# Gated linear attention and channel mix on eight cores: the scan of tiles 1 to 14 taken head by head instead of chunk by chunk

## The chip, the cores and the metric

The kernel runs on one Trainium2 chip (trn2) with 8 cores. Each core computes one of the 8 sequences of the batch and exchanges nothing with the others. The metric is the device time in microseconds of the slowest core, the median of several executions.

## The reference

One layer, for x of shape 8 x 4096 x 1024, in float32:

```python
# attention: 4 heads, key width 256 and value width 512 a head
q = heads(x @ Wq, DK) * scale; k = heads(x @ Wk, DK); v = heads(x @ Wv, DV)
gk = heads(log_sigmoid(x @ gk_w1 @ gk_w2 + gk_b2) / 16, DK)
S = S * exp(g_t)[..., None] + k_t[..., None] * v_t[..., None, :]      # for every token t
o_t = einsum('bhk,bhkv->bhv', q_t, S)
o = o * rsqrt(mean(o * o) + 1e-5) * g_norm_w * silu(x @ Wg)
x = layernorm(x + o @ Wo)
# channel mix, with x_prev the token before
xr = mu_r * x + (1 - mu_r) * x_prev;  xk = mu_k * x + (1 - mu_k) * x_prev
x = layernorm(x + sigmoid(xr @ W_r) * (square(relu(xk @ W_k)) @ W_v))
```

The recurrence over S is what ties the tokens together: a chunk of tokens needs the state that the chunk before it left.

## The kernel before

The 4096 tokens of a core are 16 tiles of 256 tokens (`NT = 16`, `LAST = 15`), and a tile is two chunks c of 128 tokens. The scan is done chunk by chunk in matrix form. For each pair (c, h) of chunk and head, called a slot here (eight in a tile, numbered 0 to 7 in the order in which they are taken):

- `scan_out` on TensorE: the masked scores of the chunk times V (line 567), then the two halves of the queries times the state SB (line 573), into the one bank OB. The second part waits at line 570 for `vsb` of the chunk before, that is, until both casts that write this head's SB are done. The first part waits until the gate of the slot before has read OB.
- `scan_state` on TensorE: keys times values, two products (line 587) into the banks DB.
- VectorE: `state` adds the two products to the float32 state U with its decay EAC (line 1129, twice), `gate` multiplies the output by its norm factor RSD and the silu GR into OG (line 1146), `state_cast` writes the decayed state as bfloat16 into SB (line 1138, twice).
- ScalarE: `square_o` squares the output and sums it (line 883), which GpSimd turns into RSD (lines 403 and 406), for which the gate waits.

Ahead of each slot's scan_out TensorE projects a part of the next tile: values in slots 0 to 3 (line 513), keys in 4 and 5, queries in 6 and 7 (line 533), and behind it the silu gate's input of the next slot (`g_unit`, line 513). These results leave PSUM through a ring of four banks, so a unit waits for the reader of the unit four places before it. `scores` makes the scores of all four heads of a chunk (line 555) and `mask` masks them into PM (line 1107); both stand in the slot with `h == 0`. In slots 1 and 2 VectorE also does `cumulate` of the next tile's decays (line 1064, two scans a slot), between gate and state_cast. After the square of slot 3 ScalarE does `exps` of the next tile: five exponentials and two table loads in all before the silu of slot 4.

Every engine runs its own list in the written order. The order of the pairs comes from `slots(i)`, which TensorE, ScalarE, VectorE and GpSimd all go through; `g_order` is the order in which the six blocks of GR are given out, and `og_order`, derived from `slots`, that of the three buffers OG, each holding two heads of a chunk. SP's queue stores each such half and then loads and transposes KF into KT for the next tile. Tiles 1 to 14 run in the loop at line 704; tile 0 has an order of its own, and tile 15 is woven together with the first output product. Behind the scan follow 16 tiles of output product and channel mix, which the change doesn't touch.

Of the kernel before, what the change touches and what calls it, by code (L numbers as in the profile page):

```python
# [13 lines left out]
NT = L // T  # L14
LAST = NT - 1
# [68 lines left out]
def build_program():  # L84
    table = Table()
    build(table, False)
    return build(table, True)


def build(tb_, known):  # L90
# [25 lines left out]
    with ExitStack() as ES:  # L116
# [97 lines left out]
        def slots(i):  # L214

            if i == 0:
                return [(0, 0), (0, 1), (1, 0), (0, 2), (1, 1), (0, 3), (1, 2), (1, 3)]
            return [(c, h) for c in range(2) for h in range(4)]

        g_order = []  # L220
        for h in range(4):
            g_order += [(0, 0, h), (0, 1, h)]
        g_order += [(i, c, h) for i in range(1, NT) for c in range(2) for h in range(4)]
        g_block = {key: n for n, key in enumerate(g_order)}
        scan_order = [(i, c, h) for i in range(NT) for c, h in slots(i)]
        scan_at = {key: n for n, key in enumerate(scan_order)}
        gate_before = {}
# [144 lines left out]
        def _(g):  # L372
# [74 lines left out]
            for i in range(NT):  # L447
                for n, (c, h) in enumerate(slots(i)):
                    gate_stat(i, c, h)
                    if i == LAST and n == 4:  # L450
                        norm_stat("y", 0, 0)
                    if n == 1 and 1 <= i and i + 2 < NT:
                        load_xt(i + 2)
                    if n == 3 and 2 <= i <= 11:
                        if i >= 3:
                            g.wait_ge(*at("cv", i - 3))
                        g.dma_start(out=conv[i - 2][0], in_=conv[i - 2][1]).then_inc(*landed("cv", i - 2))
# [15 lines left out]
        def _(t):  # L473
# [211 lines left out]
            for n, (c, h) in enumerate(slots(0)):  # L685
                scan_out(0, c, h)
                scan_state(0, c, h)
                for unit in woven.get(n, []):
                    if unit[0] == "q":
                        q_unit(1, unit[1])  # L690
                    elif unit[0] == "g":
                        g_unit(0, unit[1], unit[2])
                    elif unit[0] == "z":
                        z_product(2)
                    else:
                        g_unit(1, 0, 0)
# [695 lines left out]
```

## Time and profile before

| what | value |
|---|---|
| time, median of 3 runs | 1440.0 us (1439.02 to 1440.31) |
| the profiled execution's own time | 1440.9 us |
| its span, slowest core (core 6) | 1439.0 us; cores from 1434.8 |
| TensorE busy | 1401.1 us, 97% of the span |
| VectorE busy | 873.5 us, 61% |
| ScalarE busy | 618.0 us, 43% |
| GpSimd busy | 234.5 us, 16% |
| mean granted clock of TensorE, by core | 0.995 to 0.997 |

PE is TensorE, PEld its weight loads, DVE VectorE, ACT ScalarE, POOL GpSimd, SP the SyncE with its DMA queue. The table sums over the whole program; the scan tiles lie between about 106 and 847 us. A busy TensorE is not TensorE at its peak: matmuls overlap, so that a matmul's record lasts longer than the distance to the next one's start.

### The profile page before, as it was taken

What the parts mean: (1) busy time and instruction counts of PE and PEld (TensorE: products, weight loads), DVE (VectorE), ACT (ScalarE), POOL (GpSimd) and SP (SyncE); (2) the same over time, 40 slices, a digit from 0 to 9 for tenths busy, and PEclk for the clock granted to TensorE, in tenths of its full rate; (3) what the DMA queues carried; (4) which work ended last, traced back from release to release, by engine and by line L of the source; (5) the groups of instructions that cost most, each with busy time, mean ns of one, the idle gap of its engine ahead of it and who ended that gap; (6) DMA issues with size and microseconds to landing.
All of it is one profiled execution on the core that took longest, in us unless ns stands there. A gap on an engine that the chain in (4) does not pass through costs nothing.

```text
span 1439.0 us, 25786 instructions; the slowest of 8 cores (1434.8 to 1439.0 us)
## 1 busy us (share of the span) xinstructions
PE 1401.1 (97%) x8320; PEld 789.3 (55%) x8320; DVE 873.5 (61%) x1432; ACT 618.0 (43%) x978; POOL 234.5 (16%) x649
## 2 busy tenths in 40 slices
PE   5999999999999999999999999999999999999996
PEld 2655565565565565566556554555555555555553
DVE  2476676667666666667667674655555555565554
ACT  2536446455455554554644623333333333333332
POOL 2011111111111111111111112222222122222211
PEclk9999999999999999999999999999999999999998
DMA  9972133234134134144112198254555445444411
GB/s 148 172 125 45 45 67 69 43 67 74 37 67 82 30 67 81 31 67 82 38 31 52 47 240 250 64 116 121 101 129 115 110 106 106 105 103 103 103 45 59
DMA packets 157831, 127.39 MB, mean 89 GB/s; under 512 B 135235, under 2 KB 135491, under 8 KB 154374
## 3 DMA queue, kind: packets, MB, share of 16 engines
q1 hardware_dynamic: 151798, 94.16, 27.4%
q0 software_dynamic: 5904, 31.59, 13.9%
q8 instruction: 71, 1.16, 0.3%
q14 instruction: 58, 0.48, 0.1%
HBM read 90.73 MB, written 44.04 MB: 94 GB/s over the span
## 4 chain that ended last, share of the span: by engine, by line
PE 95%; DMA 2%; issue 1%; DVE 1%; ACT 1%; POOL 0%; DVEq 0%; ACTq 0%; POOLq 0%
PE PS L513 30%; PE PS L533 16%; PE PS L597 15%; PE PS L787 8%; PE PS L800 8%; PE PS L813 7%; PE PS L573 4%; PE PS L587 4%; PE PS L567 2%; DMA WV<-wv 2%; PE PS L503 1%; PE PS L555 1%; PE PS L489 0%; DVE U L1129 0%; ACT F L853 0%
## 5 line engine op out<-in xcount | busy, mean ns | idle before, releaser
L1129 DVE SCALAR_TENSOR_TENSOR U<-U,EAC,PS 128x512 f32<-128x512 f32 x240 | 168.6, 744 | 127.1 <-PE PS L587 127.1
L513 PE MATMUL PS<-WG,XB 128*128 128x512 bf16 x1024 | 241.7, 379 | 0.0
L513 PE MATMUL PS<-WV,XB 128*128 128x512 bf16 x992 | 227.9, 381 | 3.2 <-DMA WV<-wv 1.3
L597 PE MATMUL PS<-WO,OT 128*128 128x512 bf16 x1024 | 225.7, 380 | 2.4 <-DVE WO L1154 2.4
L597 PEld LDWEIGHTS PS<-WO,OT 128*128 128x128 bf16 x1024 | 100.2, 98 | 123.7 <-issue 3.9
L513 PEld LDWEIGHTS PS<-WG,XB 128*128 128x128 bf16 x1024 | 99.1, 98 | 119.8 <-issue 3.0
L513 PEld LDWEIGHTS PS<-WV,XB 128*128 128x128 bf16 x992 | 96.3, 98 | 117.4 <-issue 8.6
L883 ACT ACTIVATE OG<-PS 128x512 bf16<-128x512 f32 x128 | 76.3, 596 | 169.4 <-PE PS L573 162.4
L403 POOL TENSOR_SCALAR MSQ<-SSQ 128x1 f32<-128x1 f32 x128 | 24.4, 190 | 745.5 <-ACT OG L883 745.4
L873 ACT ACTIVATE GR<-PS 128x512 bf16<-128x512 f32 x128 | 76.3, 597 | 138.0 <-PE PS L513 135.5
L1146 DVE SCALAR_TENSOR_TENSOR OG<-PS,RSD,GR 128x512 bf16<-128x512 f32 x128 | 96.0, 750 | 59.3 <-POOL RSD L406 56.8
L533 PE MATMUL PS<-XB,WK 128*128 128x256 bf16 x1024 | 118.8, 273 | 0.7 <-ACT V L866 0.7
L533 PE MATMUL PS<-XB,WQ 128*128 128x256 bf16 x1024 | 117.2, 273 | 0.0
L787 PE MATMUL PS<-XK,WKK 128*128 128x256 bf16 x1024 | 114.4, 273 | 0.0
L866 ACT CAST V<-PS 128x512 bf16<-128x512 f32 x128 | 74.4, 586 | 91.3 <-PE PS L513 89.1
L800 PE MATMUL PS<-WR,XR 128*128 128x512 bf16 x512 | 113.1, 379 | 0.0
L813 PE MATMUL PS<-WF,HH 128*128 128x512 bf16 x512 | 113.1, 379 | 0.0
L533 PEld LDWEIGHTS PS<-XB,WQ 128*128 128x128 bf16 x1024 | 100.1, 98 | 17.7
L533 PEld LDWEIGHTS PS<-XB,WK 128*128 128x128 bf16 x1024 | 99.5, 98 | 18.4 <-issue 1.1
L787 PEld LDWEIGHTS PS<-XK,WKK 128*128 128x128 bf16 x1024 | 100.1, 98 | 15.1 <-issue 0.4
L1138 DVE TENSOR_SCALAR SB<-U,EAC 128x512 bf16<-128x512 f32 x248 | 107.7, 476 | 0.0
L998 ACT ACTIVATE RS<-XY 128x1024 f32<-128x1024 f32 x31 | 32.8, 1057 | 158.6 <-DVE XY L1262 139.1
(108 smaller groups left out, 1587.3 us busy)
## 6 DMA issues: line engine op xcount, KB each, us to landing
og<-OG SPq DMA_DIRECT2D x64, 256.0 KB, 2.8
XY<-x SPq DMA_DIRECT2D x16, 1024.0 KB, 6.2
out<-XY SPq DMA_DIRECT2D x31, 512.0 KB, 3.3
XB<-xt POOLq DMA_DIRECT2D x16, 512.0 KB, 5.9
WG<-wg POOLq DMA_DIRECT2D x4, 1024.0 KB, 71.8
wobf<-wo POOLq DMA_DIRECT2D x4, 1024.0 KB, 10.8
WO<-wobf SPq DMA_DIRECT2D x2, 2048.0 KB, 13.6
WV<-wv POOLq DMA_DIRECT2D x3, 1024.0 KB, 28.8
```

The lines of the kernel that those rows point to most:

```text
L513: mm = t.matmul(bank(b), XB[i % 3][:, k * 256 + c * 128:k * 256 + c * 128 + 128], W[:, g * 4096 + k * 512:g * 4096 + (k + 1) * 512], start ...
L533: mm = t.matmul(bank(b, e * 256, e * 256 + 256), W[:, m * 1024 + k * 128:m * 1024 + (k + 1) * 128], XB[i % 3][:, k * 256:(k + 1) * 256], s ...
L597: mm = t.matmul(PS[:, b * 512 + n * 512:b * 512 + (n + 1) * 512], OT[j % 2][:, k * 256 + c * 128:k * 256 + c * 128 + 128], WO[:, n * 8192 ...
L787: mm = t.matmul(PS[:, b * 512 + e * 256:b * 512 + (e + 1) * 256], WKK[:, m * 1024 + k * 128:m * 1024 + (k + 1) * 128], XK[j % 2][:, k * 25 ...
L800: mm = t.matmul(PS[:, b * 512 + n * 512:b * 512 + (n + 1) * 512], XR[j % 2][:, k * 256 + c * 128:k * 256 + c * 128 + 128], WR[:, n * 4096 ...
L813: mm = t.matmul(PS[:, b * 512 + n * 512:b * 512 + (n + 1) * 512], HH[j % 2][:, k * 256 + c * 128:k * 256 + c * 128 + 128], WF[:, n * 4096 ...
L866: a.copy(V[i % 2][:, c * 2048 + g * 512:c * 2048 + (g + 1) * 512], bank(place.get(("v", i, c, g), 0))).then_inc(*did("av", i, c, g))
L873: a.activation(gr(i, c, h), bank(place.get(("g", i, c, h), 0)), AF.Silu).then_inc(*did("ag", i, c, h))
L883: a.activation(og(i, c, h), bank(place.get(("o", i, c, h), 0)), AF.Square, accum_out=SSQ[:, k:k + 1]).then_inc(*did("asq", i, c, h))
L1129: v.scalar_tensor_tensor(us, us, EAC[pi % 3][:, m * 2 + pc:m * 2 + pc + 1], bank(DB[e]), ALU.mult, ALU.add).then_inc(*did("vst", i, c, h, e))
L1138: v.tensor_scalar(SB[:, m * 512:(m + 1) * 512], U[:, m * 512:(m + 1) * 512], EAC[i % 3][:, m * 2 + c:m * 2 + c + 1], None, ALU.mult).then_ ...
L1146: v.scalar_tensor_tensor(og(i, c, h), bank(place.get(("o", i, c, h), 0)), RSD[:, k:k + 1], gr(i, c, h), ALU.mult, ALU.mult).then_inc(*did( ...
```

## The change

Tiles 1 to 14 take their pairs in the order (0,0), (1,0), (0,1), (1,1), (0,2), (1,2), (0,3), (1,3), instead of all heads of chunk 0 and then all heads of chunk 1. Tiles 0 and 15 keep their orders. The blocks of GR follow the same order. What each slot number does beside its pair (projections, scans, exponentials, loads) is tied to the number and stays.

```diff
--- before.py
+++ after.py
@@ -215,12 +215,14 @@
 
             if i == 0:
                 return [(0, 0), (0, 1), (1, 0), (0, 2), (1, 1), (0, 3), (1, 2), (1, 3)]
+            if i < LAST:
+                return [(c, h) for h in range(4) for c in range(2)]
             return [(c, h) for c in range(2) for h in range(4)]
 
         g_order = []
         for h in range(4):
             g_order += [(0, 0, h), (0, 1, h)]
-        g_order += [(i, c, h) for i in range(1, NT) for c in range(2) for h in range(4)]
+        g_order += [(i, c, h) for i in range(1, NT) for c, h in slots(i)]
         g_block = {key: n for n, key in enumerate(g_order)}
         scan_order = [(i, c, h) for i in range(NT) for c, h in slots(i)]
         scan_at = {key: n for n, key in enumerate(scan_order)}
```

Two lines more stand above everything else, so a line of before has a number higher by two in the changed kernel.

TensorE, tile 1, slots 1 and 2, before (PM_66 holds the masked scores of chunk 0, PM_67 those of chunk 1; V_52 and KT_58 are values and transposed keys of this tile, XB_61 the input of the next):

```order
L513 MATMUL PS<-WG,XB_60 128x512 x8
L513 MATMUL PS<-WV,XB_61 128x512 x16
L567 MATMUL PS<-V_52,PM_66 128x512
L573 MATMUL PS<-SB,QF_56 128x512 x2
L587 MATMUL PS<-V_52,KT_58 128x512 x2
```

The same place now:

```order
L515 MATMUL PS<-WG,XB_60 128x512 x8
L515 MATMUL PS<-WV,XB_61 128x512 x8
L557 MATMUL PS<-QF_56,KF_57 128x128 x8
L515 MATMUL PS<-WV,XB_61 128x512 x8
L569 MATMUL PS<-V_52,PM_67 128x512
L575 MATMUL PS<-SB,QF_56 128x512 x2
L589 MATMUL PS<-V_52,KT_58 128x512 x2
```

The scores of chunk 1 have come in between the two value units of slot 1, and the output product there is chunk 1's, which reads the SB of the slot before.

VectorE, the end of slot 1 to slot 4 of tile 2, before (EAC_75 holds the decays of tile 1, EAC_76 those of tile 2; U<-U,EAC,PS is a state update with the decay of the chunk before, SB<-U,EAC a cast, OG a gate, F_49<-RST,F_48 the cumulative scans, KF a key product, PM_67 the mask of chunk 1):

```order
L1138 TENSOR_SCALAR SB<-U,EAC_76 128x512 x2
L1129 SCALAR_TENSOR_TENSOR U<-U,EAC_75,PS 128x512 x2
L1146 SCALAR_TENSOR_TENSOR OG_63<-PS,RSD,GR 128x512
L1064 SCALAR_TENSOR_TENSOR F_49<-RST,F_48 128x512 x2
L1138 TENSOR_SCALAR SB<-U,EAC_76 128x512 x2
L1129 SCALAR_TENSOR_TENSOR U<-U,EAC_75,PS 128x512 x2
L1146 SCALAR_TENSOR_TENSOR OG_63<-PS,RSD,GR 128x512
L1138 TENSOR_SCALAR SB<-U,EAC_76 128x512 x2
L1082 TENSOR_TENSOR KF_57<-PS,F_48 128x2x2x128
L1107 TENSOR_TENSOR PM_67<-PS,MASK 128x512
L1082 TENSOR_TENSOR KF_57<-PS,F_48 128x2x2x128
L1129 SCALAR_TENSOR_TENSOR U<-U,EAC_76,PS 128x512 x2
```

The same place now:

```order
L1140 TENSOR_SCALAR SB<-U,EAC_76 128x512 x2
L1131 SCALAR_TENSOR_TENSOR U<-U,EAC_75,PS 128x512 x2
L1148 SCALAR_TENSOR_TENSOR OG_65<-PS,RSD,GR 128x512
L1066 SCALAR_TENSOR_TENSOR F_49<-RST,F_48 128x512 x2
L1140 TENSOR_SCALAR SB<-U,EAC_76 128x512 x2
L1131 SCALAR_TENSOR_TENSOR U<-U,EAC_76,PS 128x512 x2
L1148 SCALAR_TENSOR_TENSOR OG_63<-PS,RSD,GR 128x512
L1140 TENSOR_SCALAR SB<-U,EAC_76 128x512 x2
L1084 TENSOR_TENSOR KF_57<-PS,F_48 128x2x2x128 x2
L1131 SCALAR_TENSOR_TENSOR U<-U,EAC_75,PS 128x512 x2
```

VectorE's list has the same kinds of instructions in slots 2 and 3, scans before the casts included; but slot 3 now belongs to chunk 1 of the head of slot 2 (its update takes EAC_76, the decay of its own tile), and the mask has left the two key products of slot 4.

## Rows read from the trace of the kernel before

**Rows 1.** The page: the chain that ended last, and the stores of gated halves.

```profile
PE 95%; DMA 2%; issue 1%; DVE 1%; ACT 1%; POOL 0%; DVEq 0%; ACTq 0%; POOLq 0%
...
og<-OG SPq DMA_DIRECT2D x64, 256.0 KB, 2.8
```

**Rows 2.** Windows: stretch, length, busy of PE, PEld, DVE, ACT, POOL; clock, DMA.

```profile
318.10:370.98 52.88, 52.77 (x330) 30.52 (x328) 35.06 (x55) 27.86 (x47) 7.03 (x18) 1.00 0.30 61
...
861.50:864.00 2.50, 2.50 (x8) 0.86 (x6) 0.00 (x0) 0.22 (x1) 0.00 (x0) 0.54 1.05 308
```

**Rows 3.** Timelines of TensorE and VectorE, slots 2 and 3: start, duration, engine, instruction.

```profile
335.81 0.38 PE L567 MATMUL PS<-V,PM 128*128 128x512 bf16 x1
...
342.07 0.38 PE L567 MATMUL PS<-V,PM 128*128 128x512 bf16 x1
342.28 0.60 PE L573 MATMUL PS<-SB,QF 128*128 128x512 bf16 x2
...
337.01 1.40 DVE L1129 SCALAR_TENSOR_TENSOR U<-U,EAC,PS 128x512 f32<-128x512 f32 x2 [0.82 <-PE PS L587]
338.69 0.75 DVE L1146 SCALAR_TENSOR_TENSOR OG<-PS,RSD,GR 128x512 bf16<-128x512 f32 x1 [0.28 <-POOL RSD L406]
339.36 2.33 DVE L1064 TENSOR_TENSOR_SCAN F<-RST,F 128x512 f32<-128x512 bf16 x2
341.61 0.86 DVE L1138 TENSOR_SCALAR SB<-U,EAC 128x512 bf16<-128x512 f32 x2
```

**Rows 4.** The same two engines in tile 14, end of slot 2 and slot 3.

```profile
817.39 0.85 DVE L1138 TENSOR_SCALAR SB<-U,EAC 128x512 bf16<-128x512 f32 x2
...
818.08 0.59 PE L573 MATMUL PS<-SB,QF 128*128 128x512 bf16 x2
```

**Rows 5.** The end of tile 0, all engines.

```profile
101.51 0.87 DVE L1138 TENSOR_SCALAR SB<-U,EAC 128x512 bf16<-128x512 f32 x2
...
101.95 0.38 PE L567 MATMUL PS<-V,PM 128*128 128x512 bf16 x1
...
102.53 0.59 PE L573 MATMUL PS<-SB,QF 128*128 128x512 bf16 x2 [0.20 <-DVE SB L1138]
```

**Rows 6.** Casts of slots 0 and 4, and the starts that read SB one slot later.

```profile
326.83 0.88 DVE L1138 TENSOR_SCALAR SB<-U,EAC 128x512 bf16<-128x512 f32 x2
...
353.64 0.87 DVE L1138 TENSOR_SCALAR SB<-U,EAC 128x512 bf16<-128x512 f32 x2
...
329.77 0.59 PE L573 MATMUL PS<-SB,QF 128*128 128x512 bf16 x2
...
355.35 0.59 PE L573 MATMUL PS<-SB,QF 128*128 128x512 bf16 x2
```

**Rows 7.** Slot 0: the scores on TensorE, what follows them, and the mask.

```profile
320.28 0.61 PE L555 MATMUL PS<-QF,KF 128*128 128x128 bf16 x8
320.72 0.73 PE L503 MATMUL PS<-ZB,GW 128*128 128x256 bf16 x4
...
321.06 0.69 DVE L1107 TENSOR_TENSOR PM<-PS,MASK 128x512 bf16<-128x512 f32 x1 [1.34 <-PE PS L555]
```

**Rows 8.** ScalarE's silu of slot 4, and TensorE's first key unit of slot 5.

```profile
350.50 0.60 ACT L873 ACTIVATE GR<-PS 128x512 bf16<-128x512 f32 x1
...
351.64 3.66 PE L533 MATMUL PS<-XB,WK 128*128 128x256 bf16 x32
```

**Rows 9.** Slot 4: the mask on VectorE, the second key unit and the output product.

```profile
348.01 0.68 DVE L1107 TENSOR_TENSOR PM<-PS,MASK 128x512 bf16<-128x512 f32 x1
...
347.07 1.91 PE L533 MATMUL PS<-XB,WK 128*128 128x256 bf16 x16
348.84 0.38 PE L567 MATMUL PS<-V,PM 128*128 128x512 bf16 x1
```

**Rows 10.** Tile 15: eight matmuls behind the long wait, and eight of the kind later.

```profile
859.59 2.81 PE L597 MATMUL PS<-WO,OT 128*128 128x512 bf16 x8 [2.40 <-DVE WO L1154]
...
865.81 1.89 PE L597 MATMUL PS<-WO,OT 128*128 128x512 bf16 x8
```

## The prediction

> **What bounds the kernel now.** The chain that ended last comes first: it lies on TensorE for 95% of the span [rows 1]. So a change pays or costs only where TensorE stops, or stops less. Next the windows: in the profile's tile of 318.10 to 370.98 us (one scan tile, period 52.9 us) TensorE is busy for 52.77 of 52.88 us at a granted clock of 1.00 [rows 2]. There is nothing to gain in the scan tiles; the question is which wait the new order makes late. I read that from the timelines of one tile, engine by engine, and call a pair (chunk c, head h) a slot, numbered 0 to 7 in the order in which the tile takes them.
>
> **What the change moves.** No instruction is added or taken away. Four things move in each of tiles 1 to 14:
>
> 1. The distance between (0,h) and (1,h) falls from four slots to one. The output product of (1,h) reads SB, which VectorE's casts of (0,h) write (line 570 waits for them), so each odd slot now waits for the casts of the slot just before it. From (1,h) to (0,h) of the next tile the distance grows from four slots to seven.
> 2. The score products of chunk 1 and their mask go from slot 4 to slot 1.
> 3. With the scores gone from slot 4, TensorE reaches slot 5 sooner after slot 3, while ScalarE's work in between (the exponentials, line 851 on) keeps its length.
> 4. The stores of gated halves alternate between chunks, and a half is complete after slots 2, 3, 6 and 7 instead of 1, 3, 5 and 7.
>
> **The casts, slot by slot.** All times are those of one tile of before. In slot 2, TensorE's output product starts at 335.81 and that of slot 3 at 342.07, its part that reads SB at 342.28. VectorE's chain in slot 2 is: two state updates from 337.01, the gate at 338.69 (after 0.28 us of waiting for GpSimd's RSD), the two cumulative scans at 339.36 (2.33 us together), and only then the casts from 341.61, which end at 341.61 + 0.86 = 342.47 [rows 3]. The scans stand between gate and cast, and that is what makes this slot the critical one. Both times hang on TensorE's slot 2 and keep their distance when the slots shift. Near the end of the scan it is the same: in tile 14 the casts end at 817.39 + 0.85 = 818.24, and the reading product starts at 818.08 [rows 4]. Over the 14 tiles the casts end 0.16 to 0.19 us after the start that TensorE now has; the rows shown are the first kind and the last.
>
> How long from a cast's end to TensorE's start? One place of before has just this wait, at the end of tile 0: the casts end at 101.51 + 0.87 = 102.38, the waiting product starts at 102.53, which is 0.15 us later. It also shows how the loss counts: the product in front of it started at 101.95, and without a wait the next one follows 0.21 us behind (342.07 to 342.28), so here 0.37 us were lost though the table calls only 0.20 of it idle [rows 3, 5]. In the new order slot 3 therefore starts reading SB at 342.47 + 0.15 = 342.62 instead of 342.28 (both moved alike): a loss of 0.34 in this tile, 0.31 in tile 14; I take 0.33. Behind the waiting product on TensorE stand the state product, the next gate projection and all the rest, and nothing later in the tile has slack to give it back, since TensorE is never short of work there. **14 tiles by 0.33 us: +4.6 us.**
>
> Slot 0 to 1: the casts end at 327.71 and are wanted at 329.77, or at 330.21 with the scores in front: hidden with 2 us to spare. Slot 6 to 7 has neither scans nor a late ScalarE and is like it. Slot 4 to 5: the casts end at 354.51 and are wanted at 355.35, 0.84 us to spare [rows 6], but this margin shrinks, as the third move says.
>
> **The scores and the mask.** The eight score products take 320.72 - 320.28 = 0.44 us of TensorE, in either slot. In slot 0 the mask starts 0.78 us after the scores and ends at 321.75, 1.47 us after their start; that is 1.03 us after the scores are through, and 1.18 with the 0.15 us of handover [rows 5, 7]. In slot 1 a projection unit of eight matmuls, 0.215 us apart and so 1.7 us long, stands between scores and output product, and VectorE is free from 327.71, about when these scores start [rows 6]. So the mask is hidden there, with 0.5 us to spare. What is taken away: in slot 4 the mask ran from 348.01 to 348.69, behind a key product on VectorE, and the output product started at 348.84; the sixteen key matmuls before it, begun at 347.07, need 1.75 us (32 of the kind lie between 351.64 and 355.35 less 0.21), which gives 348.82 [rows 6, 8, 9]. That is 0.02 us a tile: **-0.3 us**.
>
> **ScalarE between slots 3 and 5.** ScalarE starts the exponentials right after slot 3's square and works without a gap until the silu of slot 4, from 350.50 to 351.10; that silu frees the PSUM bank into which TensorE starts the next key unit at 351.64 [rows 8]. Slot 3 moves later by 0.44 us against slot 5, and ScalarE with it: 351.54. With the 0.15 us of the handover (measured for VectorE only; zero below, 0.15 above) TensorE could start at 351.69: 0.05 us late. Bounds 0 and 0.15; I take 0.05, 14 times: **+0.7 us**. By the same shift slot 4's gate and casts come 0.44 later: the margin of slot 5 becomes 0.84 - 0.44 - 0.15 + 0.05 = 0.30 us, so still hidden.
>
> **Stores and loads.** A buffer OG is used again three slots or more after its half is complete, which is over 18 us at a slot's 6.3 us (335.81 to 342.07); a store lands in 2.8 us [rows 1, 3]. The transposes of KF on SP's queue stand behind the second store of a tile, which still follows slot 3, and wait for the key products of slots 4 and 5 as before. They cost nothing; if the cover were gone, ScalarE's square would wait first.
>
> **The sum** is 4.6 + 0.7 - 0.3 = +5.0 us. The profiled execution took 1440.9 us (span 1439.0), which gives 1445.9; it lies 0.9 above the median of the three runs, 1440.0, so I predict **1445.0 us**.
>
> **Rivals.**
>
> *The wait is half covered.* If only what the tables call idle counted (0.33 less the 0.17 us by which a matmul's record outlasts the start of its successor), the casts cost 14 x 0.16 = 2.2 us and the time is 1440.0 + 2.2 + 0.4 = 1442.6. The start times in tile 0 speak against it. Chance 0.09.
>
> *Not slower: slot 2's casts come in time.* It takes 0.33 us less on the way from slot 2's output product to the casts. The only give on VectorE is the 0.28 us of waiting for RSD before the gate, and it would need all of it and the 0.17 us of handover. Nothing in the order frees that path: ScalarE's square and GpSimd's two operations keep their neighbours in slot 2. If it did, the rest is +0.4, and 1440.4. It decides from 0.33 us on; below that it gives 1.4 us back for each 0.1. Chance 0.07, most of it for what the trace does not show.
>
> *Slot 5 waits as well.* If slot 4's gate came more than 0.30 us later than reckoned (GpSimd, ScalarE), each further 0.1 us costs 1.4 us; with 0.3 us beyond the margin it is 1445.0 + 4.2 = 1449.2. Chance 0.07.
>
> *The clock falls.* In tile 15 TensorE waits 2.40 us in one piece; behind it the granted clock is 0.54 over 861.50 to 864.00, near the lower level of 1.2 GHz, and eight matmuls take 2.81 us in place of 1.89 [rows 2, 10]. If the new stall did this in each of 14 tiles, at 0.92 us each, it were 1445.0 + 12.9 = 1457.9. Chance 0.03. The tile of before has small stops of its own at the full clock, so a third of a microsecond should not do it.
> The Trainium skill ("TensorE: Matmul & The Clock Gate", section "A second HAM failure mode: psum-queue depth-cycling") says that short, frequent idling between groups of matmuls can itself make the clock oscillate between its two levels. By that rule this rival would be the likely one. The granted clock of 1.00 in the tile shown speaks against the rule here.
>
> **How the numbers follow.** The forecast has 0.74; its own range is 1443.3 to 1446.7 (0.05 to 0.15 us of ScalarE's wait, 0.29 to 0.36 us of the casts', and whether tile 15's slow stretch falls as before). Half covered 0.09, not slower 0.07, slot 5 0.07, clock 0.03. Eight in ten: 1442.0 to 1448.0, which takes in the half-covered case and leaves out the not-slower one, the clock and most of slot 5. A difference below 0.2%, 2.9 us, can't be told from none on this kernel. Slower by more: 0.74 + 0.07 + 0.03 and a little of the half-covered case, 0.86; within: 0.11; faster: 0.03.
>
> **What the changed profile would show.** In the table of waits TensorE's product that reads SB waits for VectorE's casts about 15 times, some 0.17 us each by the table, and no longer once; the start to start from the output product's first matmul to that one is 0.55 us in slot 3 and 0.21 us in slots 1, 5 and 7; the period of a tile is 53.2 us instead of 52.9; the first key unit of slot 5 waits a few hundredths for ScalarE. Wrong would be: waits in slot 5 too, a granted clock below 1.00 in tiles 1 to 14, or casts of slot 2 that end before TensorE wants them.

## The result, and the profile after

| | before | after |
|---|---|---|
| median, 6 runs each | 1439.9 us (1439.02 to 1440.31) | 1444.75 us (from 1444.08) |
| profiled execution | 1440.9 us | 1444.3 us |
| spans of its 8 cores | 1434.8 to 1439.0 us | 1439.8 to 1442.4 us |
| granted clock, by core | 0.995 to 0.997 | 0.995 to 0.997 |

The changed kernel is slower by 4.8 us: ratio 1.0036 [1.0023, 1.0048]. The forecast was 1445.0 (1442.0 to 1448.0). One of after's runs took 1509.25 us, with four cores at a lower clock (0.94 to 0.97), as happens to any kernel here; the ratio leaves it out, and the median of the other five is 1444.66 us.

The chain that ended last, on the page, is where the new cost first has a name. Shares are of the span, by engine and then by line:

```profile
PE 90%; DVE 4%; issue 2%; DMA 2%; POOL 1%; ACT 1%; DVEq 0%; POOLq 0%; ACTq 0%
PE PS L515 25%; PE PS L535 16%; PE PS L599 15%; PE PS L789 8%; PE PS L802 8%; PE PS L815 7%; PE PS L575 4%; PE PS L589 3%; DVE F L1066 2%; PE PS L569 2%; DMA WV<-wv 2%; PE PS L505 1%; PE PS L557 1%; DVE SB L1140 1%; ACT OG L885 1%
```

VectorE's share went from 1% to 4% [rows 1], and two of its lines stand in the chain by name: the scans (line 1066) and the casts (line 1140). A share of the chain isn't a loss, since TensorE was busy through most of the time that the chain spends on VectorE. The loss is what TensorE waits for. Its table of waits, core 1 (line waiting <- what it waited for: us in all, times, longest):

```profile
PE PS L575 <- DVE SB L1140: 2.6, 15, 0.2
PE PS L599 <- DVE WO L1156: 2.4, 1, 2.4
```

Before, the first of these was a single wait, the one in tile 0 [rows 5]. Now there are 15: that one, and one in each of tiles 1 to 14. The windows of two scan tiles (stretch, length, busy of PE, PEld, DVE, ACT, POOL, clock, DMA):

```profile
318.20:371.44 53.24, 52.96 (x330) 30.41 (x328) 35.17 (x56) 27.76 (x48) 7.05 (x18) 1.00 0.30 60
371.44:424.68 53.24, 52.96 (x330) 30.40 (x328) 34.87 (x56) 27.76 (x48) 7.06 (x18) 1.00 0.29 60
```

A tile is 53.24 us long, against 52.87 from the same instruction to the same one a tile later before (a hundredth less than the window of [rows 2]). So 0.37 us a tile, and 14 of them are 5.2 us. The granted clock of these stretches is 1.00, the upper level of 2.4 GHz. Now slots 2 to 5 of that tile. First TensorE (start, duration, engine, instruction, idle before and its releaser):

```profile
335.90 0.38 PE L569 MATMUL PS<-V,PM 128*128 128x512 bf16 x1
336.12 0.59 PE L575 MATMUL PS<-SB,QF 128*128 128x512 bf16 x2
...
342.16 0.38 PE L569 MATMUL PS<-V,PM 128*128 128x512 bf16 x1
342.71 0.59 PE L575 MATMUL PS<-SB,QF 128*128 128x512 bf16 x2 [0.17 <-DVE SB L1140]
343.14 0.59 PE L589 MATMUL PS<-V,KT 128*128 128x512 bf16 x2
...
345.30 3.66 PE L535 MATMUL PS<-XB,WK 128*128 128x256 bf16 x32
348.79 0.38 PE L569 MATMUL PS<-V,PM 128*128 128x512 bf16 x1
...
349.87 1.89 PE L515 MATMUL PS<-WG,XB 128*128 128x512 bf16 x8
351.67 3.65 PE L535 MATMUL PS<-XB,WK 128*128 128x256 bf16 x32
355.38 0.59 PE L575 MATMUL PS<-SB,QF 128*128 128x512 bf16 x2
```

and VectorE, with the mask of slot 1 at the top:

```profile
328.26 0.69 DVE L1109 TENSOR_TENSOR PM<-PS,MASK 128x512 bf16<-128x512 f32 x1 [0.90 <-PE PS L557]
...
339.46 2.33 DVE L1066 TENSOR_TENSOR_SCAN F<-RST,F 128x512 f32<-128x512 bf16 x2
341.70 0.86 DVE L1140 TENSOR_SCALAR SB<-U,EAC 128x512 bf16<-128x512 f32 x2
...
354.06 0.87 DVE L1140 TENSOR_SCALAR SB<-U,EAC 128x512 bf16<-128x512 f32 x2
```

How to read them. In slot 2 the second part of the output product starts 0.22 us behind the first (336.12 - 335.90). In slot 3 it starts 0.55 behind (342.71 - 342.16), because the casts end at 341.70 + 0.86 = 342.56. The loss is the difference of the starts, 0.33 us, although the row says 0.17: the row counts from the end of the record before, and a matmul's record outlasts the start of its successor. In slot 5 the casts end at 354.93 and the reader starts at 355.38; less the handover of 0.15 (342.56 to 342.71 here) the margin is 0.30 us.

ScalarE's silu of slot 4, on which the key unit of slot 5 waits for its bank:

```profile
350.93 0.60 ACT L875 ACTIVATE GR<-PS 128x512 bf16<-128x512 f32 x1
```

It ends at 351.53, and the key unit starts at 351.67.

### The profile page after: what moved, and what is told of

The parts are those of the page before. It is cut to its first block, busy times and chain, and to the rows that moved or that the text cites. A ratio compares the mean times of both kernels' runs of the same rounds, so it can differ in the third digit from the quotient of the medians.

```text
span 1442.4 us, 25786 instructions; the slowest of 8 cores (1439.8 to 1442.4 us)
## 1 busy us (share of the span) xinstructions
PE 1402.3 (97%) x8320; PEld 787.0 (55%) x8320; DVE 874.0 (61%) x1432; ACT 616.7 (43%) x978; POOL 237.0 (16%) x649
## 4 chain that ended last, share of the span: by engine, by line
PE 90%; DVE 4%; issue 2%; DMA 2%; POOL 1%; ACT 1%; DVEq 0%; POOLq 0%; ACTq 0%
PE PS L515 25%; PE PS L535 16%; PE PS L599 15%; PE PS L789 8%; PE PS L802 8%; PE PS L815 7%; PE PS L575 4%; PE PS L589 3%; DVE F L1066 2%; PE PS L569 2%; DMA WV<-wv 2%; PE PS L505 1%; PE PS L557 1%; DVE SB L1140 1%; ACT OG L885 1%
```

## The experiments

The theory is that of the prediction: (a) VectorE's scans stand between gate and casts in slot 2, so slot 3 waits, with all of its delay in start times going into the tile; (b) ScalarE, which gets its square later against slot 5, frees a PSUM bank 0.07 us late; and the mask's gain in slot 4 takes 0.03 us off; nothing else. The rivals in the tests were that only the idle time of the tables counts, that the place of the scores has the greater part, and that any order with a head's chunks near each other loses. Each time is compared with runs of the kernel before on the same chip. "Tile" is the period of a scan tile, 52.87 us in before and 53.24 us in after. "Old order" is that of before.

| run | order | also changed | ratio | tile, us |
|---|---|---|---|---|
| e1_casts_first | changed | casts before scans | 1.0007 [0.9998, 1.0017] | 52.91 |
| e2_old_casts_first | old | casts before scans | 0.9994 [0.9985, 1.0003] | 52.87 |
| e3_scores_early | old | scores and mask in slot 1 | 1.0003 [0.9994, 1.0013] | 52.91 |
| e4_one_more_scan | changed | a third scan in slot 2 | 1.0142 [1.0127, 1.0157] | 54.35 |
| e5_distance_two | two heads by two | | 1.0080 [1.0066, 1.0093] | 53.60 |
| e6_casts_and_silu_first | changed | as e1, silu before exponentials | 1.0001 [0.9992, 1.0010] | 52.84 |
| e10_changed_again | changed | nothing | 1.0042 [1.0030, 1.0055] | 53.24 |
| e9_old_slot0 | old | slot 0 of TensorE rearranged | 0.9964 [0.9952, 0.9976] | 52.47 |
| e7_new_all | changed | e6 and e9 | 0.9960 [0.9947, 0.9973] | 52.44 |
| e11_changed_early_load | changed | one load of tile 15 earlier | 1.0031 [1.0019, 1.0043] | 53.24 |
| e12_new_all_early_load | changed | e7 and e11 | 0.9956 [0.9944, 0.9969] | 52.44 |
| e13_old_slot0_early_load | old | e9 and e11 | 0.9960 [0.9947, 0.9974] | 52.47 |

**The casts before the scans.**

```diff
+                    state_cast(i, c, h)
                     if n in (1, 2):
                         cumulate(...)
-                    state_cast(i, c, h)
```

> The changed order, but in slots 1 and 2 VectorE makes the two casts before the two cumulative scans. Theory (the whole start-to-start delay of 0.33 us in slot 3 counts, 14 times 4.6 us, and the rest is ScalarE's 0.07 us less the mask's 0.02): the wait of slot 3 is gone, the time is 1444.8 - 4.6 = 1440.2 us, within 0.2% of before. Rival (only the table's idle of 0.17 us counts, and the rest of the loss comes from elsewhere in the new order): 1444.8 - 2.4 = 1442.4 us. Rival (the loss has nothing to do with the casts): 1444.8 us.

VectorE and TensorE in the same tile as above, core 2:

```profile
337.39 0.75 DVE L1148 SCALAR_TENSOR_TENSOR OG<-PS,RSD,GR 128x512 bf16<-128x512 f32 x1 [0.28 <-POOL RSD L408]
338.06 0.87 DVE L1140 TENSOR_SCALAR SB<-U,EAC 128x512 bf16<-128x512 f32 x2
338.85 2.33 DVE L1066 TENSOR_TENSOR_SCAN F<-RST,F 128x512 f32<-128x512 bf16 x2
...
340.77 0.38 PE L569 MATMUL PS<-V,PM 128*128 128x512 bf16 x1
340.98 0.59 PE L575 MATMUL PS<-SB,QF 128*128 128x512 bf16 x2
...
348.15 1.89 PE L515 MATMUL PS<-WG,XB 128*128 128x512 bf16 x8
349.95 3.65 PE L535 MATMUL PS<-XB,WK 128*128 128x256 bf16 x32
```

The same work in another order on one engine, and the wait is gone: the casts end at 338.93, two microseconds before they are wanted, and the start to start in slot 3 is 0.21. The tile falls from 53.24 to 52.91, by all of the 0.33 us, not by the 0.17 of the waits table. The 0.04 us that are left above the 52.87 of before are point (b) less the mask's gain: from the gate unit to the key unit of slot 5 it takes 349.95 - 348.15 = 1.80 us, as in after. The medians of this run (1442.2 to 1441.2 us) agree, but by themselves they would not rule out that only the idle time counts, which has 1.0017 at the end of the interval; the tile does.

> The order of before, with the casts before the scans in slots 1 and 2. Theory: in the order of before nobody waits for these casts within three slots, so nothing changes: 1439.9 us. Rival (casts first is a gain by itself, whatever the order, for instance because it frees VectorE's path to the next slot): 1435 to 1437 us, and then the run with the new order says nothing about the distance.

The same edit in the old order moves the tile by nothing. So e1 took away a wait that the new order had made; it didn't bring in a gain of its own.

**The scores alone.** The old order, with `if h == 0` around scores and mask made `if n < 2: scores(i, n)`, so that chunk 1's are made in slot 1:

> The order of before, only the scores and the mask of chunk 1 go from slot 4 to slot 1. Theory: no wait for casts; the first key unit of slot 5 starts 0.07 us late behind ScalarE's silu and slot 4's output product 0.02 us earlier: 14 times 0.05 makes +0.7 us, 1440.6 us, and the profile shows 1.80 us instead of 1.73 from the gate unit to the key unit of slot 5. Rival (the moved scores and mask carry the loss): 1443 to 1445 us.

TensorE, slot 5, core 4:

```profile
350.14 1.89 PE L513 MATMUL PS<-WG,XB 128*128 128x512 bf16 x8
351.94 3.65 PE L533 MATMUL PS<-XB,WK 128*128 128x256 bf16 x32
```

Again 1.80 us, where before had 1.72: its gate unit, below, starts at 349.92, and the key unit at 351.64 [rows 8].

```profile
349.92 1.89 PE L513 MATMUL PS<-WG,XB 128*128 128x512 bf16 x8
```

With no change to the order of the heads the tile is 52.91, the same 0.04 us over before as e1. So the small part comes from the place of the scores, and the large one from the distance of the chunks.

**One scan more.** The changed kernel, with a third cumulative scan of 512 columns in slot 2, ahead of the casts; its output is one that this tile makes anyway, and ScalarE's exponentials wait for it:

```diff
                         cumulate(...)
+                    if n == 2:
+                        v.wait_ge(*at("vcs", nxt, 2))
+                        v.tensor_tensor_scan(F2[:, 1024:1536], RST[:, :], F1[:, 1024:1536], 0.0, ...)
                     state_cast(i, c, h)
```

> The changed kernel with one scan more in slot 2, ahead of the casts (it writes what is there already; ScalarE's exponentials wait for it too). Theory (VectorE's chain to the casts is what ends last in slot 3): each of 14 tiles grows by the whole scan, 1.17 us start to start and up to 0.1 us for the wait ahead of it: +16.4 to +17.8 us, 1461.2 to 1462.6 us. Rival (half covered): growth of about 1.0 us a tile, 1459 us or less. Rival (another wait binds): below +5 us.

VectorE and TensorE in tile 6, core 5:

```profile
400.89 1.20 DVE L1204 TENSOR_TENSOR_SCAN F<-RST,F 128x512 f32<-128x512 bf16 x1
402.01 0.86 DVE L1142 TENSOR_SCALAR SB<-U,EAC 128x512 bf16<-128x512 f32 x2
...
401.24 0.38 PE L569 MATMUL PS<-V,PM 128*128 128x512 bf16 x1
403.01 0.59 PE L575 MATMUL PS<-SB,QF 128*128 128x512 bf16 x2 [1.39 <-DVE SB L1142]
```

The scan's record is 1.20 us, but the casts start 1.12 behind it. The output product of slot 4 starts 6.63 us behind that of slot 3 in after, and 7.74 here in twelve of the 14 tiles, 1.11 more. In the tile shown it is 7.85, because its gate waited 0.39 us for RSD instead of 0.28; in one other it is 8.11, for a reason left open. TensorE pays one for one for what VectorE does between gate and casts: there is no slack left in that place. That is 14 x 1.11 = 15.5 us and 0.5 more from the two longer tiles, and with after's 5.2 it is 21.2; the medians differ by 20.9 (1462.1 to 1441.2). The expectation had 1.17 us or more a tile, so the scan's share was set a little high.

**Chunks two slots apart.** The order (0,0) (0,1) (1,0) (1,1) (0,2) (0,3) (1,2) (1,3):

> The changed kernel with the order (0,0) (0,1) (1,0) (1,1) (0,2) (0,3) (1,2) (1,3) in tiles 1 to 14: chunk 1 of a head comes two slots after chunk 0; scores and mask of chunk 1 stand in slot 2. Theory (it is the distance of one slot that makes the scans stand in the way): no wait for casts anywhere, since slot 3 reads what slot 1 cast; left is ScalarE's 0.07 us in slot 5: 1.0005 times before, about +0.7 us. Rival (any order that shortens the distance costs the same): 1.0035. Rival (scans of slot 2 and the mask now in the same slot delay the output product of slot 2): then the product of slot 2 waits for the mask, some tenths of a us a tile.

This was to be free by my theory, and is the slowest order of all. TensorE's waits, and VectorE and TensorE at the start of slot 2 in one tile:

```profile
PE PS L569 <- DVE PM L1109: 7.3, 14, 0.5
```

```profile
441.18 2.33 DVE L1066 TENSOR_TENSOR_SCAN F<-RST,F 128x512 f32<-128x512 bf16 x2
443.43 0.86 DVE L1140 TENSOR_SCALAR SB<-U,EAC 128x512 bf16<-128x512 f32 x2
444.20 0.68 DVE L1109 TENSOR_TENSOR PM<-PS,MASK 128x512 bf16<-128x512 f32 x1
...
442.18 0.61 PE L557 MATMUL PS<-QF,KF 128*128 128x128 bf16 x8
445.04 0.38 PE L569 MATMUL PS<-V,PM 128*128 128x512 bf16 x1 [0.52 <-DVE PM L1109]
```

No wait for casts is left. Instead chunk 1's scores now fall in slot 2, and their mask on VectorE stands behind slot 1's scans and casts: the scores are through at about 442.6, but the mask starts only at 444.20 and ends at 444.88. The output product is 0.69 us late by the distance of slots 1 and 2 (7.39 against 6.70), and the tile is 0.73 longer than before, which is 0.69 with (b)'s 0.07 less the mask's 0.03. The changed order escapes this, since its mask in slot 1 has only slot 0's work ahead of it. Here it is slot 1's pair of scans that stands in the way, in the changed order slot 2's. This cause is read from the trace; no run of this order with its scans moved was made. Of the 11.4 us between the medians (1451.2 to 1439.8) the tiles explain 10.2; the slowest core also has the wait that the next run is about.

**The silu before the exponentials.** e1, and on ScalarE in slot 3 `silu` of slot 4 before `exps`:

> The changed kernel with casts before scans (e1) and with ScalarE's silu of slot 4 ahead of the exponentials. Theory: the distance from slot 4 to slot 5 falls from 6.37 to 6.30 us and the tile from 52.91 to 52.84 us, 0.03 us less than before's 52.87 because the mask has left slot 4: 0.9997 to 1.0002 times before. Rival (the exponentials, later by about 1.2 us, delay key product or gate of slot 4): 6.37 us or more from slot 4 to 5.

TensorE, slot 5:

```profile
347.98 1.89 PE L515 MATMUL PS<-WG,XB 128*128 128x512 bf16 x8
349.70 3.66 PE L535 MATMUL PS<-XB,WK 128*128 128x256 bf16 x32
```

1.72 us, as in before: part (b) is ScalarE's lateness. The tile is 52.84, which is the mask's 0.03 under before. With both waits gone the changed order costs nothing and gains nothing that can be measured.

**The changed kernel once more**, to have a second ratio, and to see a core that waits for something new:

> The changed kernel once more, unaltered, on the chip of the kernels timed with it, so that they can be held against it as well as against before. Expected: 1.0035 times before. In its profile a tile lasts 53.24 us, and the cores are looked through for the wait of tile 15's first output product for its transposed load, which e1 showed on some cores and the changed kernel did not.

Waits and the place in TensorE's timeline, core 6:

```profile
PE PS L599 <- DMA OT<-og: 2.2, 1, 2.2
```

```profile
855.56 1.89 PE L599 MATMUL PS<-WO,OT 128*128 128x512 bf16 x8 [2.17 <-DMA OT<-og]
```

On 3 of the 8 cores, the slowest among them (1446.0 us), the first output product of tile 0, which is woven into tile 15, waits 1.7 to 2.2 us for the transposed load of its gated output. The kernel before had this on none of its cores, nor had the first profile of after. What it queues behind is seen on SP in e1, where core 2 waited 2.00 us (start, time in the queue, engine):

```profile
824.38 15.56 SPq L270 DMA_TRANSPOSE KT<-KF  x4
840.20 6.07 SPq L286 DMA_TRANSPOSE OT<-og  x1
```

The four key transposes of tile 15 take 15.6 us of this queue, while 4 MB of WO are being loaded. On the slowest core of before:

```profile
825.71 13.47 SPq L268 DMA_TRANSPOSE KT<-KF  x4
839.44 6.27 SPq L284 DMA_TRANSPOSE OT<-og  x1
```

On the other cores of before they took 10.8 to 13.8 us, on those of after 11.8 to 14.5. The new order doesn't start them later: the first one starts 22.80 to 22.82 us ahead of the output product on the eight cores of before, and 22.85 to 22.86 on those of after. What starts 0.4 us later is only the load of WO in front of them (25.9 us ahead of the product instead of 26.3). The margin is thin in both: on one core of before the transposed load ended 2.29 us ahead of the product with no wait, and where TensorE did wait, the product started 2.2 to 3.2 us behind the load's end. Over the profiled cores of all runs that have this load in its old place, a wait of 0.2 to 2.2 us stands on 2 of 24 with the scores in slot 4 and on 17 of 64 with them earlier. That is a leaning, not a proof: chance isn't excluded, and no run here shows how the order would bring it about. The test is to take the load out of the way:

```diff
                 key_transposes(i + 1, 0)
+                if i == NT - 2:
+                    s.wait_ge(*at("vk", i + 1, 3))
+                    load_gated(0)
                 key_transposes(i + 1, 1)
-                if i == NT - 2:
-                    load_gated(0)
```

> The changed kernel; only SP's queue in tile 14 differs: the transposed load of tile 0's gated outputs stands ahead of the second pair of key transposes instead of behind it. Theory (the wait of tile 15's first output product for this load, seen on 3 of 8 cores of the changed kernel's second profile and on none of before's, is real and lies on SP's queue): the wait is gone on all cores, the tiles still last 53.24 us, and the time is 1.0035 to 1.0040 times before instead of 1.0042. Rival (the load lands late because the DMA engines are full, not because it is issued late): the wait stays on some cores. Rival (the second pair of key transposes now comes too late for tile 15): a new wait at the state product of slot 2 of tile 15.

SP's queue and TensorE's first product, as above:

```profile
829.19 7.33 SPq L270 DMA_TRANSPOSE KT<-KF  x2
836.83 10.85 SPq L286 DMA_TRANSPOSE OT<-og  x1
847.78 2.54 SPq L270 DMA_TRANSPOSE KT<-KF  x2
...
852.04 1.89 PE L600 MATMUL PS<-WO,OT 128*128 128x512 bf16 x8
```

No core waits for it now, here or in e12 and e13 (0 of 24). So the wait hangs on this load's place in SP's queue. The tile keeps its 53.24, and the ratio is 1.0031 against e10's 1.0042, a little below the 1.0035 expected; the intervals overlap, so what this wait costs the median, up to about 1 us, stays open.

**Slot 0.** The tile of before has a stop of its own at the start: behind the scores at 320.28 and the first two gate products at 320.72 [rows 7] the next value unit starts at 321.57, 0.85 us later, where gate products need 0.44. TensorE's row of before:

```profile
321.57 1.89 PE L513 MATMUL PS<-WV,XB 128*128 128x512 bf16 x8
```

In the old order I put that value unit before the second pair of gate products, on TensorE and in ScalarE's copies:

```diff
                     if h == 0:
                         scores(i, c)
+                    if n < 4:
+                        v_unit(nxt, n // 2, 2 * (n % 2) + 1)
                     if n == 0:
                         for p in range(2, 4):
                             gate_product(...)
-                    if n < 4:
-                        v_unit(nxt, n // 2, 2 * (n % 2) + 1)
```

> The order of before; in slot 0 the second value unit is made ahead of the second pair of gate products, and ScalarE copies it out ahead of their exponentials. In before, TensorE starts the last gate product and the second value unit of slot 0 some 0.25 us late in each tile, behind ScalarE's table load and exponentials. Theory: this goes, 14 times 0.25 makes -3.5 us, 0.9976 times before. Rival (the wait moves to the gate products or to slot 1's units): no change.

TensorE, start of a tile, core 7:

```profile
369.70 0.61 PE L555 MATMUL PS<-QF,KF 128*128 128x128 bf16 x8
370.14 1.89 PE L513 MATMUL PS<-WV,XB 128*128 128x512 bf16 x8
371.87 0.60 PE L503 MATMUL PS<-ZB,GW 128*128 128x256 bf16 x4
372.31 0.38 PE L567 MATMUL PS<-V,PM 128*128 128x512 bf16 x1
```

Now each starts when its predecessor is through: 0.44 us behind the scores, 1.73 behind the value unit, 0.44 behind the gate products. The gain is 0.40 us a tile, as 0.85 - 0.44 = 0.41 has it. I had expected 0.25, from the idle time in the table: the mistake that the prediction had avoided for the casts. Tile 1 has no such stop (TensorE goes from 109.40 to 109.84 there), and one tile gains 0.68, since its stop in before was 0.28 longer: 5.5 us by the tiles, 5.0 by the medians (1439.8 to 1434.8).

**All together.** e7 has the changed order with the casts and the silu first and slot 0 rearranged; e12 and e13 add the early load to e7 and to e9.

> The changed order with three things undone that TensorE waits for in a tile: casts before scans in slots 1 and 2 (0.33 us), ScalarE's silu of slot 4 ahead of the exponentials (0.07), and in slot 0 the second value unit ahead of the second pair of gate products (0.25). Theory: the tile lasts 52.6 us, the time is 0.9975 to 0.9980 times before, like the old order with the last of the three alone; the head by head order then costs nothing and brings nothing. Rival (silu first delays the exponentials by over 1 us and with them key product, state update or gate of slot 4): a new wait in slot 5, 0.2 us or more a tile.

> The head by head order with casts first, silu first and slot 0's second value unit first (as in e7), and with the early load of e11. Theory: tiles of 52.44 us as in e7 and no wait for the load: 0.9955 to 0.9960 times before. Rival: as e7, 0.9960, with waits for the load on one or two cores.

> The order of before with slot 0's second value unit first (as in e9), and the early load of e11. Theory: tiles of 52.47 us as in e9: 0.9958 to 0.9964 times before, not to be told from the head by head order of e12, whose tile is 0.03 us shorter (0.4 us in all).

The medians are 1434.9, 1433.6 and 1434.1 us, against 1439.8 of before. All beat both kernels, by slot 0, and e7 goes below its expected 0.9975 for the same reason as e9. Between the orders nothing can be told: 1433.6 and 1434.1 differ by less than the intervals, as the tiles (52.44 and 52.47) say they should, 0.03 us by 14 being 0.4 us.

## Why the prediction was right, and where it missed

- **The casts' wait, +0.33 us in 14 tiles**: right in place, count and size. The start to start is 0.55 in slot 3, the handover 0.15 as in tile 0 [rows 5], and e1 takes away just 0.33 a tile. That starts count and not idle time was the choice on which the sum stood. The half-covered rival would have a tile of 53.07 (52.87 + 0.16 + 0.04); it is 53.24.
- **ScalarE, +0.05**: the mechanism is shown by e3 (there without the new order) and e6 (gone with the silu first). The size is 1.80 - 1.72, 0.07 to 0.08, so 1.0 us in all where 0.7 stood. The handover was taken rightly, 0.15 predicted and 0.14 measured (351.53 to 351.67). The shift was not: the silu ended 0.54 us ahead of the key unit's start in before (351.10 to 351.64), and 0.06 ahead of where that start would be without the wait now (351.53, against 349.87 + 1.72 = 351.59), so it moved by 0.48 where the scores' 0.44 was reckoned. The mask's gain moves slot 5 forward too, and that was left out here.
- **Slot 4's mask, -0.02**: in after 32 key matmuls lie between 345.30 and the output product at 348.79, 3.49 us with no wait for the mask. The tile's sum asks for -0.03: 0.33 + 0.07 - 0.03 = 0.37.
- **The mask in slot 1**: hidden. It ends at 328.95, its reader starts 0.69 us later, 0.54 beyond the handover; 0.5 was predicted.
- **Slot 5**: its margin is 0.30 us, the number predicted.
- **The clock**: 1.00 in the scan tiles of after. The rule of the Trainium skill ("TensorE: Matmul & The Clock Gate", "A second HAM failure mode: psum-queue depth-cycling") would have made it swing, and doesn't show here; nor does it in e4, where stops of 1.3 us by the record in each tile (18.4 us in 14) left the granted clock of the scan tiles at 1.00. The dip behind the 2.40 us wait of tile 15 is there before and after.
- **Stores and loads, "they cost nothing"**: for the buffers OG and the transposes of KF this holds, as no wait for either is in the table. The step didn't follow SP's queue to what stands behind them at the end of tile 14, the load of the first gated output, for which TensorE waits up to 2.2 us on some cores of some executions. The profile of after has no such wait, so it has no part in the 0.37 us of a tile; whether the new order makes it likelier isn't shown.
- **Two numbers beside the sum**: the rival "not slower" asks for 0.17 us of handover, where the prediction's own reading has 0.15, and the forecast's range begins at 0.05 us for ScalarE though its bound was zero. Neither enters the sum.
- **The sum**: +5.0 predicted, 14 x 0.37 = 5.2 by the tiles, 4.8 by the medians [3.3 to 6.9 from the ratio's interval]. The span of the slowest core alone would have said 3.4 (1439.0 to 1442.4): the slowest is a different core in each, and the medians of the two dies (1437.0 and 1436.7 before, 1442.1 and 1441.0 after) say 4.7.

## What to carry to other kernels

When a change brings a producer and its reader nearer, look in the slot with the most work queued between them on the producer's engine: here two scans of 2.33 us stood ahead of two casts of 0.86 that another engine was waiting for, and putting the casts first cost nothing. Price a wait on a pipelined engine by the distance of the starts against the same distance without a wait, never by the idle time of a table. And follow each queue to what stands last in it at the end of a phase: here one load was in time on some cores and 2 us late on others with the same code, and an earlier place in the queue ended that.

## What was not expected of the hardware

- The waits repeat to 0.01 us in all 14 tiles, so that differences of 0.03 us a tile can be read from one trace, though no median shows them.
- Four transposing loads of KF took 10.8 to 15.6 us of SP's queue beside the 4 MB load of WO (before, after and e1), and the load behind them varied enough between cores of one execution to be in time on some and 2 us late on others.
- The table's idle was short of the delay by 0.16 us at the casts (0.17 for 0.33), and by as much in slot 0 (0.25 for 0.41): a matmul's record of 0.38 us lasts 0.17 longer than the 0.21 us to its successor.
